# Keys of the 64-dimension attention: written whole into a small buffer and brought to the operand by transfers

**Profile.** How to read it: one execution, slowest core, us unless ns; L and a number is a source line. 1 busy time by engine, 2 the same in 40 slices (tenths; PEclk the granted TensorE clock), 3 DMA queues, 4 the chain that set the end, 5 groups by cost and what they waited for, 6 DMA issues and landing times. The chain is left out here.

```text
span 883.3 us, 16055 instructions; the slowest of 8 cores (878.7 to 883.3 us)
## 1 busy us (share of the span) xinstructions
PE 744.2 (84%) x5660; PEld 362.0 (41%) x5660; DVE 643.2 (73%) x1349; ACT 479.8 (54%) x902; POOL 410.3 (46%) x353
## 2 busy tenths in 40 slices
PE   2677885888889999999889956895899999999795
PEld 1434331444444555655545643441233333332342
DVE  2666867788888888788786847886887888881334
ACT  1244671345556666566544401690277777677694
POOL 4712340566666666666667724643022226300363
PEclk9989996899999999999999976896699999999798
DMA  6010003000000000000000000100010002100000
GB/s 179 13 40 6 30 1 110 1 20 20 20 20 19 20 20 20 20 20 19 20 20 20 14 10 28 25 2 12 1 34 29 28 28 63 34 1 1 1 1 12
DMA packets 20077, 21.69 MB, mean 25 GB/s; under 512 B 5108, under 2 KB 14070, under 8 KB 19998
## 3 DMA queue, kind: packets, MB, share of 16 engines
q1 hardware_dynamic: 17360, 18.21, 7.7%
q10 hardware_dynamic: 2638, 2.46, 1.0%
HBM read 12.27 MB, written 0.26 MB: 14 GB/s over the span
## 5 line engine op out<-in xcount | busy, mean ns | idle before, releaser
L1548 POOL TENSOR_TENSOR wide_acc<-wide_acc,exps 128x512 f32<-128x512 f32 (+1 forms) x164 | 209.0, 1274 | 88.6 <-ACT exps L1499 75.5
L1025 ACT ACTIVATE exps<-banks 128x512 f32<-128x512 f32 (+1 forms) x272 | 154.7, 603 | 109.8 <-PE banks L937 107.5
L1499 ACT ACTIVATE exps<-banks 128x512 f32<-128x512 f32 (+1 forms) x208 | 122.3, 597 | 117.9 <-PE banks L1397 109.6
L1580 DVE TENSOR_REDUCE wide_mpart<-banks 128x1 f32<-128x400 f32 (+1 forms) x256 | 138.2, 572 | 47.4 <-PE banks L1375 36.2
L1114 DVE TENSOR_REDUCE cross_mpart<-banks 128x1 f32<-128x400 f32 (+1 forms) x256 | 132.2, 568 | 32.1 <-PE banks L914 28.5
L1409 PE MATMUL banks<-exps,values 128*64 128x256 f32 (+1 forms) x832 | 111.9, 393 | 0.0
L1375 PE MATMUL banks<-keys,wide_Q 128*128 128x400 f16 (+1 forms) x256 | 85.1, 356 | 31.2 <-DVE wide_mpart L1580 22.9
L1396 PE MATMUL banks<-wide_Q,keys 128*128 128x256 f16 (+1 forms) x416 | 103.0, 275 | 0.7 <-DVEq L1599 0.7
L1397 PE MATMUL banks<-wide_Q,wide_whole 128*128 128x256 f16 (+1 forms) x416 | 102.8, 275 | 0.0
L914 PE MATMUL banks<-keys,queries_apart 128*128 128x400 f16 (+1 forms) x256 | 84.7, 365 | 13.1 <-PEq L867 9.0
L300 ACT ACTIVATE keys<-banks 64x512 f16<-64x512 f32 (+1 forms) x128 | 64.0, 500 | 46.9 <-PE banks L272 45.7
(11 more groups left out here) (231 smaller groups left out, 1134.2 us busy)
## 6 DMA issues: line engine op xcount, KB each, us to landing
wide_whole<-keys SPq DMA_DIRECT2D x32, 200.1 KB, 3.1
moe_whole<-in_moe_w SPq DMA_DIRECT2D x16, 256.0 KB, 3.0
wide_whole<-in_ctx ACTq DMA_DIRECT2D x1, 768.0 KB
wide_whole<-in_ctx SPq DMA_DIRECT2D x1, 768.0 KB
wide_whole<-in_wide_wk ACTq DMA_DIRECT2D x1, 512.0 KB, 5.9
wide_whole<-in_wide_wv ACTq DMA_DIRECT2D x1, 512.0 KB, 8.0
queries_apart<-room SPq DMA_DIRECT2D x32, 16.0 KB, 1.8
room<-in_wide_wq SPq DMA_DIRECT2D x1, 512.0 KB, 3.4
```

The lines of the kernel that those rows point to most:

```text
L1025: nc.scalar.activation(P[0:kn[kt], (g * STEPS + s) % 8].rearrange("p j q -> p (j q)"), psB[0:kn[kt], s % 2], ACT.Exp, scale=SCALE).then_in ...
L1499: nc.scalar.activation(P[0:kn[t], (p * KT + t) % 8].rearrange("k i q -> k (i q)"), psB[0:kn[t], (p * KT + t) % 2], ACT.Exp, scale=SCALE).t ...
L1548: nc.gpsimd.tensor_tensor(out[0:kn[t]], out[0:kn[t]], exps_of(p, t)[0:kn[t]], ALU.add).then_inc(p_summed, 1)
L1580: nc.vector.tensor_reduce(mpart[:, t, 1 - i, part:part + 1], k.ps[:, SCORE_BANKS[ch % AB], 0:cuts[part + 1] - cuts[part]], AX.X, ALU.max). ...
```

**Old kernel.**

| | us |
|---|---|
| time, median of 3 (range) | 884.83 (882.85 to 885.82) |
| the profiled execution: its own time | 885.08 |
| its span on the slowest core | 883.3 |
| busy: TensorE, weight loads, VectorE, ScalarE, GpSimd | 744.2, 362.0, 643.2, 479.8, 410.3 |
| all ScalarE key copies (L300), x128 | 64.0 |
| all VectorE key subtractions (L324), x128 | 73.5 |

**Task.**

```python
q = (x @ Wq).reshape(B, N, 16, 64).transpose(0, 2, 1, 3)          # N = 256
k = (context @ Wk).reshape(B, M, 16, 64).transpose(0, 2, 1, 3)    # M = 1601
v = (context @ Wv).reshape(B, M, 16, 64).transpose(0, 2, 1, 3)
attn = softmax(einsum('bhid,bhjd->bhij', q, k) * 64 ** -0.5)
out = einsum('bhij,bhjd->bhid', attn, v).transpose(0, 2, 1, 3).reshape(B, N, 1024) @ Wo + bo
```

**Change tried.** For the groups from 4 on, ScalarE and VectorE write the high and the low part of a key cut with one 128-partition instruction each into `staged` (two slots, for even and odd cuts). SyncE then issues four transfers for each cut, 64 partitions each, that bring them to `K1`. ScalarE waits for the transfers of the cut two before in the same slot. The copy of the high keys to `K2` (`copy_high`) waits for the transfers of its own group, and SyncE's program takes `copy_high(G)` and `spread_keys(G + 3)` in turn. TensorE's plain scores wait for the transfers, and the key units stand slightly earlier among the values.

```diff
--- before.py
+++ after.py
@@ -251,6 +251,10 @@
 
         after(eng, -1, ("C", 3))
         load(eng, 1)
+
+    def staged_no(u):
+
+        return (u[3] * 8 + u[1] - 4) * 4 + u[2]
 
     def pe_unit(pe, b, u):
         if u[0] == "W":
@@ -292,6 +296,12 @@
         if u[0] == "C":
             a, z = CCUTS[u[1]], CCUTS[u[1] + 1]
             nc.scalar.activation(k.cT[:, b + 1, 0, a:z], M(b, u)[:, 0:z - a], ACT.Copy).then_inc(ch_ready, 1)
+        elif u[0] == "K" and b >= 0:
+
+            a, z, n = CCUTS[u[2]], CCUTS[u[2] + 1], staged_no(u) // 2
+            if due(n):
+                act.wait_ge(made.spread_done[u[2] % 2], n * 64)
+            nc.scalar.activation(made.staged[:, u[2] % 2, 0, 0:z - a], M(b, u)[:, 0:z - a], ACT.Copy).then_inc(made.staged_high, 1)
         elif u[0] == "K":
 
             a, z = CCUTS[u[2]], CCUTS[u[2] + 1]
@@ -314,6 +324,14 @@
             dve.wait_ge(ch_ready, (b + 1) * 4 + u[1] + 1)
             nc.vector.tensor_tensor(k.cT[:, b + 1, 1, a:z], M(b, u)[:, 0:z - a], k.cT[:, b + 1, 0, a:z],
                                     ALU.subtract).then_inc(freed(b, u), 1)
+        elif u[0] == "K" and b >= 0:
+
+            take(dve, b, u)
+            a, z, n = CCUTS[u[2]], CCUTS[u[2] + 1], staged_no(u)
+            dve.wait_ge(made.staged_high, n + 1)
+            nc.vector.tensor_tensor(made.staged[:, u[2] % 2, 1, 0:z - a], M(b, u)[:, 0:z - a],
+                                    made.staged[:, u[2] % 2, 0, 0:z - a], ALU.subtract).then_inc(freed(b, u), 1)
+            dve.drain().then_inc(made.staged_low, 1)
         elif u[0] == "K":
 
             take(dve, b, u)
@@ -410,7 +428,7 @@
     made = Named()
     made.pe, made.act, made.dve, made.pool, made.load, made.groups = pe_unit, act_unit, dve_unit, pool_unit, load, 0
     made.K1, made.K2, made.Q1, made.Q2, made.V, made.k2_set, made.set_queries = context.K1, K2, Q1, Q2, context.V, k2_set, set_queries
-    made.hi_ready = context.hi_ready
+    made.hi_ready, made.context = context.hi_ready, context
     return made
 
 
@@ -1245,7 +1263,7 @@
             values = [("V", 0, t, b + 1) for t in range(VS[1][p - 5], VS[1][p - 4])]
         if p < 5 or not last:
             keys_made = [("Q", (p + 3) % 8)] + ([] if first and p == 0 else keys((p + 3) % 8, b if p < 5 else b + 1))
-        u += mixed(values, keys_made)
+        u += [v for v in mixed(values, keys_made + [None]) if v]
         if not (first and p == 0):
             u.insert(len(u) // 2, ("FG", p))
         if not (last and p == 7):
@@ -1333,6 +1351,10 @@
         p_summed, d_summed = sem("exps_summed"), sem("exps_summed_by_vector")
         mx_ready, ot_ready = sem("max_ready"), sem("oT_ready")
         k2_ready = [sem(f"k2_ready{i}") for i in range(2)]
+        context = made.context
+        context.staged = sb("keys_staged", [128, 2, 2, BANK], F16)
+        context.staged_high, context.staged_low = sem("keys_staged_high"), sem("keys_staged_low")
+        context.spread_done = [sem(f"keys_spread{i}") for i in range(2)]
         x1_ready, x2_ready, ve_ready, rstd_ready = sem("x1_ready"), sem("x2_ready"), sem("var_ready"), sem("rstd_ready")
 
         with nc.Block() as block:
@@ -1341,7 +1363,11 @@
                 def copy_high(G):
 
                     b, p = G // NP, G % NP
-                    sp.wait_ge(made.hi_ready, b * 32 + p * 4 + 4)
+                    if G < 4:
+                        sp.wait_ge(made.hi_ready, p * 4 + 4)
+                    else:
+                        for slot in range(2):
+                            sp.wait_ge(context.spread_done[slot], (G - 3) * 128)
                     if G < 2:
                         sp.wait_ge(k2_set, G + 1)
                     if due((G - 1) * KT):
@@ -1355,8 +1381,24 @@
                 for t, src in loads:
                     sp.dma_start(t[:], src).then_inc(w_ld, 16)
                 later.load(sp)
-                for G in range(2, NB * NP):
-                    copy_high(G)
+                def spread_keys(G):
+
+                    p, n = G % NP, G - 4
+                    sp.wait_ge(t_full, (G - 3) * KT)
+                    for c in range(4):
+                        a, z = CCUTS[c], CCUTS[c + 1]
+                        sp.wait_ge(context.staged_low, n * 4 + c + 1)
+                        for part in range(2):
+                            for i in range(HB):
+                                h = i if part == 0 else 1 - i
+                                r, o = slice(i * DQ, (i + 1) * DQ), slice(h * DQ, (h + 1) * DQ)
+                                sp.dma_start(K1[o, p % 4, i, a:z], context.staged[r, c % 2, part, 0:z - a]).then_inc(context.spread_done[c % 2], 16)
+
+                for G in range(1, NB * NP):
+                    if G > 1:
+                        copy_high(G)
+                    if G + 3 < NB * NP:
+                        spread_keys(G + 3)
                 for g in range(later.groups):
                     later.spread(sp, 0, g)
 
@@ -1367,7 +1409,11 @@
                     n = G * CA + ch
                     if ch == 0:
                         after(pe, at, ("Q", p))
-                        after(pe, -1 if bt == 0 and p < 4 else at, ("K", p, 3, bt))
+                        if bt == 0 and p < 4:
+                            after(pe, -1, ("K", p, 3, bt))
+                        else:
+                            for slot in range(2):
+                                pe.wait_ge(context.spread_done[slot], (bt * 8 + p - 3) * 128)
                     if due(n + 1 - back[ch]):
                         pe.wait_ge(s_free, n + 1 - back[ch])
                     i, t, part = chunk_of(ch)
```

**Estimate beforehand.** The prediction took TensorE to bound the 64-dimension attention, with VectorE close behind in the first batch only. From 884.8 us it added 12 stops of 4.5 us and took 8 us back: 931 us, range 900 to 952.

**Effect.** Change in run time: +11.2%.

The changed kernel takes 984.06 us (median) against 885.19 us for the kernel before, measured beside it: ratio 1.1119, 95% interval 1.1091 to 1.1146. That is 98.9 us slower. The direction was as forecast; the time lies above the range.

The account below looks back on a forecast made before the run.

Parts of the forecast that it names:

- The direction: Whole kernel: slower than before, chance 0.88, against 0.08 for faster and 0.04 for the same.
- The mechanism of the wait: Group boundaries, 64-dimension attention: in-order TensorE waits for the late copy of the high keys, 12 groups.
- What is given back: 64-dimension attention: about 27 us less VectorE work, of which 8 us come back from TensorE's idle time.
- The length of a stop: Head of each of 12 groups: TensorE waits some 4.5 us for the copy of the high keys.
- The issues: SyncE at a group's end: four key issues and the copy's first of two, 0.55 us each, precede landing.
- The keys: End of a group: with shorter work and slightly earlier units, the last keys are ready near 313.0 to 313.5 us.
- The landing: Copy of the high keys to `K2`: 3.1 us from issue to landing, ending about 318.7 us.
- The clock: TensorE's granted clock after each stop: the prediction had no term for it.
- The other side: Group boundary: copy lands within the slack, only VectorE and ScalarE relief remains, about 877 us; chance of faster 0.08.

**Why the prediction had the right sign and the wrong size.**

The main cause of the measured slowdown is an order: the changed kernel issues the copy of the high keys, which TensorE needs at the very start of a group, behind the staged transfers of keys that come into being only at the end of the group before. TensorE stopped there twelve times for 80.2 us in all. With the copy issued ahead of those transfers and all else kept, the kernel took 919.03 us in place of 984.06. The same lateness put into the old kernel, with no transfer added, took it from 886.81 to 953.04 us (one run).

**The mechanism of the wait: right.** The prediction said that TensorE would wait at the head of each of 12 groups, because its queue is in order and the copy comes late. The trace has exactly 12 such stops.

**What is given back: right in size.** The prediction took 8 us back from TensorE's idle time, not the 27 us that VectorE would save. With 128-row writes and no transfers at all, so that the keys never reach the operand, the kernel was 8.4 us faster, while VectorE was busy 30.8 us less. In the two profiles the span is 7.0 us shorter; half of that is idle time of TensorE, the other half is TensorE's busy time.

**The length of a stop: too small.** This step failed. The prediction put four key issues and the first of the copy's two behind the last keys, 0.55 us each, then 3.1 us of landing, and called it 4.5 us a group, 54 us in all. Measured were 6.7 us a group (80.2 / 12), so this term was short by 26 us. No one item makes up the 2.2 us a group:

- A slip in the sum: keys ready at 313.0 to 313.5 us, 2.75 us of issues and 3.1 us of landing end at 318.85 to 319.35 us, not at 318.7, and that is a stop of 4.6 to 5.1 us.
- The issues: the mean time from the last keys to the copy's issue was 3.25 us, where the prediction had 2.2 us (four issues). It let SyncE be free when the last keys are written. In most groups it was not: the four issues of the 512-column cut before them still had the queue. Where nothing was in the way it took 2.5 us, so this backlog is about 0.7 us a group and the higher price of an issue (0.62 us each in a row of eight) about 0.3 us.
- The keys: they were to be ready 0.7 to 1.2 us before TensorE reached the group's end. They were ready 0.43 us before it, in the mean.
- The landing: 3.86 us from the copy's first issue to TensorE's next matmul, where 3.65 us were counted.

With the second head's transfers left out, half the issues, the stops sank to 4.5 us each (54.3 / 12), and the time to 949.97 us.

**The clock: left out.** This is the second step that failed. The prediction priced a stop by its length alone and put nothing, and no reason, for the granted clock. In the 5.2 us of unbroken matmul work after each stop the granted clock was between 0.50 and 0.71, and close to 1.00 again after that; at 0.53 such a stretch costs about 2.4 us (5.2 x 0.47). TensorE's busy time for the same 5660 matmuls rose from 744.2 to 769.2 us. This term is 25 us. The old kernel with the copy late shows it without the staged transfers: 46.8 us of stops and 20.5 us of longer busy time make 67 us, and 66 us were measured.

The Trainium skill, "TensorE: Matmul & The Clock Gate", section "What's actually happening", says that the throttled state is the default one and that activity releases it. The granted clock was below 1.00 in each of the twelve stops of the full change (0.62 to 0.97 in the mean) and came back to it under work, which agrees with that. The section "HAM oscillation — how this bites in real kernels" describes the same pattern of a transfer wait repeated in a loop. The costs above are this case's own.

The account of the two profiles: the span grew by 99.3 us, of which 25.0 are longer busy time of TensorE and 74.3 are idle time, 80.2 us of new stops less 5.9 us elsewhere. The predicted 46 us had the stops at 54, nothing for the clock, and 8 us given back.

**The other side: closed twice.** The prediction held that if the copy landed in time only the relief would be left, 877 us. With the copy issued first, a second wait appeared: the plain scores, two groups ahead, stood 25.0 us for the last staged keys, TensorE was busy 11.8 us longer than in the old kernel, and the kernel was still 3.67% slower than the old one. With half the transfers on top of that it was level (885.90 and 888.17 us against 885.06), and even so the 8.4 us were not had. So getting the copy out of the way is not enough; the staging would have to be shorter in issues too. Whether fewer, larger transfers or a second issuing queue would do it without leaving keys out was not tried.

**What to carry to other kernels.**

Before a queue of transfers gets a new job, write down for each transfer already in it when its data is ready and when its reader needs it; a transfer that can go a whole group ahead must not stand behind one whose data is made last. Count the issues that are already in the queue when the last data is written, not only those of that data: here each cost about 0.6 us, and the four of the last cut often waited some 0.7 us for the four before them. On a TensorE-bound stage with gaps of several microseconds, add the stretch at the lower clock after each gap to the gap.

Work taken off a near-critical engine is worth only what the bounding engine gains by it: 31 us of VectorE's work gave 8 us here.

**What the runs showed of the hardware.**

- A stop of 5.6 to 8.3 us was followed by 5.2 us of matmuls at a granted clock between 0.50 and 0.71 (full change, twelve stops). In the old kernel with the copy late, stops of 3.6 to 4.5 us were each followed by 4.1 us of matmuls at 0.50 to 0.67; (1 - clock) x 4.1 us over the twelve is an estimate of 20 us, and 20.5 us of longer busy time were measured on top of 46.8 us of stops. The prediction had counted such stops at their length only.
- Issues of transfers by SyncE took about 0.6 us each when they came in a row: eight in 4.93 us. They took that time whether a transfer had 64 KB or 8.1 KB (2.33 us for four of the one, 2.55 and 2.33 us for four of the other).
- The staged transfers of 64 KB took a median of 2.1 us from issue to landing and those of 8.1 KB 1.8 us: an eighth of the bytes took 0.3 us less. The copies of 200.1 KB took 3.2 us. The Trainium skill, "DMA: Bandwidth & Descriptors", section "Anatomy of one DMA — SWDGE (gpsimd) path", gives a fixed part of about 2.0 us for each transfer issued by GpSimd; no run here has staged transfers issued by GpSimd, and those issued by SyncE show a landing time of about the same size. The 65-column cut, an eighth of a full one, therefore saved almost nothing in the transfers though it saved two thirds of the VectorE time (219 to 230 ns against 680).
